# Mamba scan into windowed attention: the last scan slots and the first attention tiles in one written-out order

**Profile.** One profiled execution on the slowest core, in us unless ns is written; L12 is line 12 of the kernel. 1 busy time (PEld: TensorE's weight loads), 2 busy tenths in 40 slices (PEclk: granted clock), 3 DMA queues, 4 the chain that ended last, 5 costly groups with the idle time before them and its releaser, 6 DMA issues.

```text
span 397.6 us, 6648 instructions; the slowest of 8 cores (393.7 to 397.6 us)
## 1 busy us (share of the span) xinstructions
PE 345.6 (87%) x2388; PEld 282.2 (71%) x2388; DVE 292.8 (74%) x826; ACT 215.4 (54%) x478; POOL 176.2 (44%) x153
## 2 busy tenths in 40 slices
PE   7797988899957996899999789898899999889982
PEld 4576666588747874678878579787678877579881
DVE  3676868478867474789988867887789998846674
ACT  1578557466621122468679656335568778553330
POOL 2212665165583277166687404016348678202030
PEclk9989899899996698699999999999899999899995
DMA  7800015000000000410000440023000000000001
GB/s 172 321 2 1 2 42 169 2 1 2 1 0 2 0 2 0 158 66 0 2 2 20 136 159 13 2 80 143 0 2 1 2 2 21 2 2 13 2 0 66
DMA packets 4902, 16.02 MB, mean 40 GB/s; under 512 B 646, under 2 KB 2054, under 8 KB 4358
## 3 DMA queue, kind: packets, MB, share of 16 engines
q1 hardware_dynamic: 4870, 15.60, 12.0%
HBM read 14.29 MB, written 0.66 MB: 38 GB/s over the span
## 4 chain that ended last, share of the span: by engine, by line
PE 40%; DVE 28%; POOL 10%; ACT 10%; issue 8%; DMA 2%; POOLq 0%; SPq 0%; DVEq 0%; ACTq 0%
PE psum L395 6%; DVE Pm L1555 5%; PE psum L397 5%; PE psum L396 5%; PE psum L1403 5%; POOL rnk L1643 4%; PE psum L1374 3%; PE psum L579 3%; POOL rk L1646 3%; DVE cacc L874 2%; DMA stage<-w_in 2%; PE psum L1331 2%; DVE gg L1875 2%; ACT ggT_hi L1846 1%; DVE ss L1317 1%
## 5 line engine op out<-in xcount | busy, mean ns | idle before, releaser
L1467 ACT ACTIVATE Pm<-Pm,nb,s8q 128x256 f32<-128x256 f32 x80 | 47.3, 593 | 27.0 <-DVE nb L1560 27.0
L1631 POOL TENSOR_TENSOR t<-t 128x512 f32<-128x512 f32 x11 | 14.2, 1291 | 44.8 <-DVE t L1312 44.8
L395 PE MATMUL psum<-hnT_hi,w_hi 128*128 128x384 f32 (+3 forms) x88 | 28.4, 322 | 4.8 <-DVE hnT_lo L1757 4.8
L395 PE MATMUL psum<-wqkv_hi,hT_hi 128*128 128x512 f32 x64 | 28.9, 452 | 0.9 <-DVE kT_lo L1537 0.7
L1555 DVE CUSTOM_DVE_ANT_0 Pm<-psum,mask_sets 128x256 f32<-128x256 f32 x80 | 29.1, 421 | 0.0
L874 DVE SCALAR_TENSOR_TENSOR cacc<-convx,msm,cacc 128x256 f32<-128x256 f32 x36 | 25.9, 722 | 3.5 <-ACT cacc L695 2.6
L1846 ACT ACTIVATE ggT_hi<-gg 128x384 fp32r<-128x384 f32 (+3 forms) x24 | 11.4, 473 | 30.6 <-DVE gg L1875 30.6
L447 PE MATMUL psum<-idle_data,ones 128*64 128x256 f32 x98 | 25.2, 414 | 2.5 <-DVE ones L1046 2.2
L396 PE MATMUL psum<-hnT_lo,w_hi 128*128 128x384 f32 (+3 forms) x88 | 27.2, 309 | 0.0
L397 PE MATMUL psum<-hnT_hi,w_lo 128*128 128x384 f32 (+3 forms) x88 | 27.1, 307 | 0.0
L396 PE MATMUL psum<-wqkv_lo,hT_hi 128*128 128x512 f32 x64 | 26.6, 416 | 0.0
(11 more groups left out here) (245 smaller groups left out, 1156.0 us busy)
## 6 DMA issues: line engine op xcount, KB each, us to landing
stage<-wqkv SPq DMA_DIRECT2D x2, 1536.0 KB, 8.6
stage<-w SPq DMA_DIRECT2D x2, 1386.0 KB, 8.3
tab<-rot SPq DMA_DIRECT2D x2, 768.0 KB, 11.3
stage<-w SPq DMA_DIRECT2D x2, 768.0 KB, 9.7
stage<-w_in SPq DMA_DIRECT2D x2, 612.0 KB, 8.0
xin<-x_in SPq DMA_DIRECT2D x4, 256.0 KB, 8.8
stage<-wo SPq DMA_DIRECT2D x2, 512.0 KB, 9.4
stage<-w_out SPq DMA_DIRECT2D x1, 512.0 KB, 8.8
```

The lines of the kernel that those rows point to most:

```text
L395: pe.matmul(dst, hi_w, hi_x, start=start, stop=False, skip_group_check=True)
L1467: last = act.activation(Pm[:, at, :, :], Pm[:, at, :, :], ACT.Exp, bias=nb[:, head:head + 1], scale=s8q[:, head:head + 1], accum_out=rs[:, ...
L1631: gp.tensor_tensor(t1[:, 1, :], t1[:, 1, :], t2[:, 1, :], ALU.add).then_inc(a_ksum, 1)
```

**Timings so far.**

- time, median of 3 runs: 402.74 us (399.02 to 417.14)
- the profiled execution: time, span of its slowest core: 399.41 us, 397.6 us
- busy in the span: PE, DVE, ACT, POOL: 345.6, 292.8, 215.4, 176.2 us
- chain that ended last, by engine: PE 40%, DVE 28%, POOL 10%, ACT 10%, issue 8%
- mean granted TensorE clock, die 0 and die 1: 0.946, 0.939

**Reference program.**

```python
def mamba(x):                                  # x is already layer-normalised
    xn = x * rsqrt(mean(x * x) + 1e-6) * norm_scale
    gate, ssm_in, dt_raw, B, C = split(xn @ w_in)
    h = silu(conv4(ssm_in) + conv_bias)
    dt = softplus(dt_raw + dt_bias)
    states = scan(exp(-exp(A_log) * dt), B * dt * h)      # over the tokens, 8 heads, 64 states
    return x + ((states . C) * silu(gate)) @ w_out

def layer(x):                                  # twice
    q, k, v = split(shift_token(x) @ wqkv)     # the second half of the features comes from the token before
    q, k = rotary_xpos(l2norm(q) * q_scale, l2norm(k) * k_scale)
    x = x + local_attention(8 * q, k, v) @ wo  # blocks of 128 queries on their own and the block before
    h = layernorm(shift_token(x))
    a, g = split(h @ w1 + b1)
    return x + (a * gelu(g)) @ w2 + b2

x = x + layernorm(mamba(layernorm(x)))         # x1, kept for the last line
y = layernorm(x)
for l in range(2): y = layer(y)
out = x + layernorm(y)
```

**Modification.** The slots now run to slot 5 (on DVE to slot 4); the rest of the scan (tiles 6 and 7), the tails, and the first key and query tile (KV0 = 2, Q0 = 3) stand in one order for each engine. The tails go as (2, 3), (4, 5), (6,) and (7,): the first two before attention, the last two inside steps 3 to 5 of the first layer, together with the gating and output projection of tile 7. A tail's x1 no longer has its mean taken off before the sum; POOL keeps mean times rstd in `shifts`, and ACT subtracts it in the second layer. X is made by ACT, not DVE. wqkv is split in slots 2 to 4, and wo there too, not behind the scan. In an attention step ACT copies the reciprocals, and the transposes for tile i + 2 go ahead of those for the sums. Buffers change places, and the loads of w1 and w2 no longer wait for the tails.

```diff
 # PE, behind the slots
-            for s in SLOTS[:-1]:
+            for s in SLOTS[:-2]:
                 slot(s)
-            from_state(TILES - 1, (TILES - 1) // MT % 2, (TILES - 1) % MT)
-            gated_transpose(TILES - 2)
-            pe.wait_ge(m_X, 1)
-            pe.wait_ge(m_M, ONE + TILES - NSTATE)
-            pe.wait_ge(m_yi, ONE + TILES - NSTATE)
-            first_transposes(pe, 0)
-            within(TILES - 1)
-            pe.wait_ge(a_wlo, KD)
-            project_k(pe, 0, KV0)
-            project_out(TILES - 2)
-            gated_transpose(TILES - 1)
-            pe.wait_ge(m_sgate, MT * (MG - 1))
-            project_v(pe, 0, KV0)
-            project_q(pe, 0, Q0)
-            project_out(TILES - 1)
-            transpose_k(pe, 0, KV0)
-            keep_busy(pe, 4, 3)
-            project_k(pe, 0, Q0)
-            project_v(pe, 0, Q0)
-            pe.wait_ge(m_X, 2)
-            transpose_h(pe, 0, Q0 + 1, bank=6)
-            keep_busy(pe, 4, 10)
-            transpose_k(pe, 0, Q0)
-            transpose_q(pe, 0, Q0)
+            i = TILES - 1
+            small_sums(i, i // MT % 2, i % MT, True)
+            h_tokens(i, i // MT % 2, i % MT)
+            pe.wait_ge(a_wlo, KD + 1)
+            project_k(pe, 0, KV0, bank=6)
+            decay_sums(i)
+            from_state(i - 1, (i - 1) // MT % 2, (i - 1) % MT)
+            gated_transpose(pe, i - 2)
+            within(i - 1)
+            project_k(pe, 0, Q0)
+            from_state(i, i // MT % 2, i % MT)
+            project_out(pe, i - 2)
+            project_q(pe, 0, Q0)
+            gated_transpose(pe, i - 1)
+            project_v(pe, 0, KV0)
+            transpose_k(pe, 0, KV0, bank=6)
+            within(i)
+            project_out(pe, i - 1)
+            project_v(pe, 0, Q0)
+            keep_busy(pe, 2, 4)
+            transpose_k(pe, 0, Q0)
+            keep_busy(pe, 2, 3)
+            pe.wait_ge(m_X, 2)
+            transpose_h(pe, 0, Q0 + 1, bank=6, keys_out=KV0)
+            transpose_q(pe, 0, Q0)
+            keep_busy(pe, 2, 3)
 # PE, slot
+                if s == TILES - 3:
+                    pe.wait_ge(m_sgate, MT * (MG - 1))
+                    pe.wait_ge(m_X, 1)
+                    transpose_h(pe, 0, KV0, bank=6)
+                    transpose_h(pe, 0, Q0, bank=7)
 # the tails, for all engines
+        TAILS = ((2, 3), (4, 5), (6,), (7,))
+        def tail_statistics(ve, u):
+            ve.wait_ge(m_r, ONE + TAILS[u - 1][-1] - NSTATE + 1)
...
+            statistics(ve, [r[i // MT % 2][:, i % MT, :] for i in TAILS[u - 1]], r_norm, r_bn, r_mv, r_var, 2 * u - 1, columns(u))
+        def tail_sum(ve, u):
+            ve.wait_ge(r_rstd, 2 * u - 1)
+            for i in TAILS[u - 1]:
+                last = ve.scalar_tensor_tensor(xin[:, i, :], r[i // MT % 2][:, i % MT, :], r_norm[3][:, i % MT:i % MT + 1], xin[:, i, :],
+                                               ALU.mult, ALU.add)
+            last.then_inc(m_x1, 1)
+        def tail_x1_statistics(ve, u):
...
+        def tail_x(act, u):
+            t = columns(u)
+            act.wait_ge(m_norm, 2 * u - 1)
+            act.activation(x1_shift[:, t], x1_shift[:, t], ACT.Copy, scale=-1.0).then_inc(m_norm, 1)
+            act.wait_ge(m_norm, 2 * u)
+            for i in TAILS[u - 1]:
+                last = act.activation(X[:, i, :], xin[:, i, :], ACT.Identity, bias=x1_shift[:, i % MT:i % MT + 1],
+                                      scale=x1_norm[3][:, i % MT:i % MT + 1])
+            last.then_inc(m_X, 1)
+        def tail_r_norm(gp, u):
+            layer_norm(gp, r_norm, r_var, r_rstd, 2 * u - 1, columns(u))
+            gp.wait_ge(r_rstd, 2 * u - 1)
+            gp.tensor_tensor(shifts[:, TAILS[u - 1][0]:TAILS[u - 1][-1] + 1], r_norm[1][:, columns(u), 0], r_norm[3][:, columns(u)], ALU.mult)
+        def tail_norm(gp, u):
...
 # ACT, slot: the splits
+                    convolved(g, g % 2, s == 2)     # s == 2: attention_weights_hi(act, 0, c) behind c = 0 and c = 1
-                if s == TILES - 3:
-                    for piece in range(KD):
-                        attention_weights_hi(act, 0, piece)
+                if s == 2:
+                    attention_weights_hi(act, 0, KD)
 # DVE, slot (before: piece 1 in slot 6, piece 0 on POOL, wo behind the scan)
+                if s == 3:
+                    attention_weights_lo(ve, 0, 1)
+                if s == 4:
+                    attention_weights_lo(ve, 0, KD)
...
+                if s == 4:
+                    tail_statistics(ve, 1)
+                    tail_sum(ve, 1)
+                if s == 2:
+                    attention_weights_lo(ve, 0, 0)
+                    tables(ve, 0, 0)
+                    tables(ve, 0, 1)
 # DVE, behind slot 4: the last slots, KV0 and Q0 (the lines that change order most)
+            i = TILES - 2
+            weighted(i, i // MT % 2, i % MT)
+            tail_x1_statistics(ve, 1)
...
+            rotate(ve, 0, KV0, 1, bank=6)
...
+            norms(ve, 0, KV0, 1)
+            gated_lo(ve, i - 2)
+            scanned(i - 1)
+            ve.wait_ge(a_ksum, 1)
+            rotate(ve, 0, Q0, 1)
+            from_state(i)
+            residual(ve, i - 2)
+            ve.wait_ge(a_rnk, 1)
+            norms(ve, 0, Q0, 1)
+            tail_statistics(ve, MG - 2)
+            rotate(ve, 0, Q0, 0)
+            gated_lo(ve, i - 1)
+            norms(ve, 0, Q0, 0)
+            tail_sum(ve, MG - 2)
+            scanned(i)
+            tail_x1_statistics(ve, MG - 2)
+            residual(ve, i - 1)
+            keys_lo(ve, 0, KV0, bank=6)
+            keys_lo(ve, 0, Q0)
+            shifted_lo(ve, 0, Q0 + 1, bank=6)
+            queries_lo(ve, 0, Q0)
 # POOL, behind slot 5
-            gated(TILES - 1)
-            rotated_k(gp, 0, KV0)
-            scaled_k(gp, 0, KV0)
-            tail_x1(MG - 2)
-            rotated_q(gp, 0, Q0)
-            layer_norm(x1_norm, r_var, r_rstd, 2 * MG - 4)
-            layer_norm(r_norm, r_var, r_rstd, 2 * MG - 3)
-            scale_q(gp, 0, Q0)
-            tail_x1(MG - 1)
-            rotated_k(gp, 0, Q0)
-            layer_norm(x1_norm, r_var, r_rstd, 2 * MG - 2)
-            scaled_k(gp, 0, Q0)
+            rotated_k(gp, 0, KV0, rk)
+            gated(TILES - 2)
+            scaled_k(gp, 0, KV0, rk)
+            rotated_k(gp, 0, Q0)
+            tail_r_norm(gp, 2)
+            gp.wait_ge(a_kTp, 1)
+            scaled_k(gp, 0, Q0)
+            rotated_q(gp, 0, Q0)
+            tail_norm(gp, MG - 2)
+            scale_q(gp, 0, Q0)
+            gated(TILES - 1)
 # attention step: PE
+                if l == 0 and first:
+                    gated_transpose(pe, TILES - 1)      # behind scores(i, 1)
+                    project_out(pe, TILES - 1)          # behind project_v of tile i + 1
...
-                spread_sums(pe, l, i)
-                weigh_v(i, 1)
                 if i + 2 < TILES:
                     transpose_h(pe, l, i + 2, keys_out=i + 1)
+                spread_sums(pe, l, i)
+                weigh_v(i, 1)
 # attention step: ACT
+            def sums_out(i):
+                act.wait_ge(a_rinv, qn(l, i) + 1)
+                act.activation(rinvs[:], rinv[:].unsqueeze(2).broadcast_to([P, H, DH]), ACT.Copy).then_inc(a_rinvs, 1)
+                if Q0 < i < Q0 + 4:
+                    ffn_weights_hi(i - Q0 - 1)          # ahead of exps(i, 0); before: behind keys_hi
+                if l == 0 and Q0 < i < Q0 + 3:
+                    tail_x(act, i - Q0 + 2)
+                if l == LAYERS - 1:
...
+                    unshifted(i)
 # attention step: DVE
-                ve.wait_ge(a_rinv, n + 1)
-                ve.tensor_copy(rinvs[:], rinv[:].unsqueeze(2).broadcast_to([P, H, DH])).then_inc(a_rinvs, 1)
+                if l == 0 and Q0 < i < Q0 + 3:
+                    tail_sum(ve, i - Q0 + 2)            # ahead of rotate of tile i + 1
+                    tail_x1_statistics(ve, i - Q0 + 2)  # ahead of probs(i, 0)
-                normalise(i)
                 if i + 2 < TILES:
                     shifted_lo(ve, l, i + 2)
+                normalise(i)
+                if l == 0 and i < Q0 + 2:
+                    tail_statistics(ve, i - Q0 + 3)
 # attention step: POOL
+                if l == 0 and Q0 + 1 < i < Q0 + 4:
+                    tail_norm(gp, i - Q0 + 1)           # ahead of scale_q
+                if l == 0 and i < Q0 + 3:
+                    tail_r_norm(gp, i - Q0 + 2)
```

More of the change, by code:

```diff
@@ L173, in program @@
             idle_data = mb("idle_data", [P, 2 * P])
+            act_fence = mb("act_fence", [P, 1])
+            ms = [mb(f"ms{b}", [P, MT]) for b in range(2)]
+            rms = [mb(f"rms{b}", [P, MT]) for b in range(2)]
+            sgate0 = mb("sgate0", [P, MT, DI])
+            Btok = [mb(f"Btok{b}", [P, MT, NS]) for b in range(2)]
+            BdtT0 = mb("BdtT0", [BDT, MW])
+            r = [mb(f"r{b}", [P, MT, D]) for b in range(2)]
```

(171 more changed lines are left out.)

169 lines of the change are left out of this document (72 added, 97 removed).

**Forecast.** The prediction took the stretch from 110 to 160 us to be bound by latency, a serial chain of waits: 14 us gained there, 2 us given back, about -12 us from 399.41 us, so 387 us, range 378 to 396.

**After the run.** New time over old: 0.9597, so faster.

The kernel took 384.18 us (median of 4 runs, 382.97 to 385.67) against 402.15 us for the kernel before. The ratio is 0.9597, 95% interval 0.9564 to 0.9629: faster by 4.0%, about 16 us. The profiled execution took 384.24 us; its slowest core spans 382.5 us, where the one before spanned 397.6 us.

What follows compares the result with a forecast made beforehand.

Steps and rivals of the forecast that it cites:

- 2 us given back: Estimated loss: splits on ACT and DVE in slots 2 to 4, tails and last output projection inside attention steps 3 to 5.
- What bounds the stretch: From 110 to 160 us: latency, not one engine; a serial chain of waits through POOL's residual sums and key norm.
- the overlap: Key projections start while the last scan slots run; part of the stretch's gain, given no size of its own.
- Tails off the chain: Tails of tiles 6 and 7 leave the chain before the first scores; POOL's additions alone are 2 x 1.25 us there.
- The clock: TensorE's granted clock, 0.79 and 0.85 from 110 to 160 us; at full clock PE would need about 32 us.
- The term of 14 us: Gain in the stretch from 110 to 160 us: 12 us if close to PE's 38.1 us, taken as 14 with full clock.
- The floor taken for the stretch: PE's own busy time from 110 to 160 us: 38.1 us of 50, about 32 at full clock.
- The weight splits moved to earlier slots: Three splits moved to earlier slots, listed with the stretch's gain; their work in slots 2 to 4 counted among 2 us given back.
- The reciprocals' copy: 1.53 us on DVE in an attention step, beside the POOL and PE chain; moving it gives almost nothing.
- The other side: Engines wait for each other in the last scan slots, three attention steps lengthen by 3 us each: about 408 us; slower 0.05.

**Why the prediction was right, and where its sizes were off.**

The forecast was 387 us, faster, from a gain of 14 us in the stretch between the last scan slots and the first scores, less 2 us given back. Measured were 384.18 us, a gain of about 16 us. The direction held and the time lay in the range, but both terms were too small: the gain in the stretch by about 9 us, the giving back by about 6. They partly cancelled, so that the sum came this close is in part luck.

**What bounds the stretch.** It was said to be latency and not one engine: POOL's sums and key norms one behind the other, every engine partly idle, the clock down. The traces and runs bear this out. From the small sums of the last scan tile to the first scores the old kernel took 49.15 us and the new one 26.5 us. But for the first 0.7 us of it, PE was busy for 36.18 of 48.50 us before and for 25.08 of 25.80 us after.

**The main cause is the overlap**: the projections, rotations and norms of the first key and query tile run between the pieces of the last scan slots, so that waits of the scan and waits of the attention fill each other. With these tiles put back behind the scan, and all else as after, the kernel took 395.33 us, 11.1 us more; in the traces 9.0 us of it stand at the end of attention step 6. With the tails of tiles 6 and 7 ahead of the first softmax in both, the overlap was still worth 5.7 us (394.24 against 388.51). With overlap and tails both undone the kernel took 394.24 us, still 1.8% less than the old one: that share has other parts of the new order as its cause. The traces show one that may count, a wait of PE of 3.96 us behind the first tail, which is gone there; how the share divides is not shown.

**Tails off the chain.** The prediction named this first: the tails of tiles 6 and 7 (the layer norms and the sum behind the scan) leave the chain to the first scores. Alone it gains nothing that can be told: with the first tiles behind the scan, the kernel took 394.24 us with the late tails ahead of the softmax and 395.33 us with them inside the attention steps. With the overlap they are worth 4.3 us (388.51 against 384.18). In the traces the first exponentials start 8.3 us later with the tails ahead of them, and 6.3 us without the overlap, while the two steps that no longer carry a tail give back 5.0 us in either case.

**The clock.** The stretch was to lose 12 us at the clock as it was, and 2 more for a clock that rises. Twelve small matmuls placed in PE's gaps of the old kernel, and nothing else, held the granted clock at 1.00 through the last slots and gave 395.96 us, 0.7 to 2.0% less. So the clock is a real part of the cost of waiting; how it divides from the order cannot be said, as the new order holds the clock by being busy.

**The term of 14 us was mis-sized.** The floor taken for the stretch was PE's own busy time, 38.1 of 50 us, or 32 us at full clock, and the gain was set at 14, between the 12 and the 18 that these leave. The stretch from the small sums of the last scan tile lost 22.65 us. By PE's own time, an estimate from the two traces: its idle time fell from 12.3 to 0.7 us, which is the 12 us of the forecast; the clock gave back 6.5 us and not 2, as 36.18 us busy at a mean clock of 0.82 are 29.7 us of full-speed work; and PE's work in the stretch, which the floor took as fixed, fell by another 4.6 us, to 25.08 us at 1.00. About 4 us of that can be named: the last output projection with its transposes moved into step 3 (2.1 us), the transposes of the first X moved into slot 5 (0.8), and there are 20 fill-in matmuls for 26 (1.1).

**The 2 us given back were mis-sized as well,** and not where they were put. They were to pay for the weight splits in slots 2 to 4 and for the tails and the last output projection inside attention steps 3 to 5. Slots 2 to 4 took 41.3 us before and 41.0 after, so nothing was lost there, and step 3, which took the output projection in, became 0.9 us shorter. The profiles show 8.4 us elsewhere: 3.6 us ahead of the small sums of the last scan tile (2.4 of them already at the head of slot 2, and 1.6 in slot 5; on the mean of the eight cores it is 2.4 us in all) and 2.4 us in each of steps 4 and 5, which carry a tail. Of the 1.6 us in slot 5, 0.8 are the transposes that moved there, and 0.6 also come when the splits alone are moved in the old kernel. PE's work in those steps is the same; with the transposes for the tile after next put back behind those for the sums in each step, PE's wait for the tail's X fell from 1.50 to 0.53 us and each step got shorter by about 1 us of the 2.4; another 0.9 us is lost ahead of that, where DVE has the tail's own pieces. What costs 2.4 us by slot 2 was not tried.

**Splits and copy.** The weight splits moved to earlier slots were counted in the list of what the change does to the stretch; made alone in the old kernel they gave 400.78 us, a ratio of 0.9995. The reciprocals' copy on ACT was forecast to give almost nothing. The traces agree, though no run has it alone: step 6 went from 14.2 to 13.9 us, and all from step 7 on took 178.3 us before and 178.5 after, with five such copies moved in the second layer.

**The other side.** Waits between engines in the written-out order and three steps longer by 3 us each would have made it slower. Steps 4 and 5 did lengthen, by 2.4 us, but step 3 became 0.9 us shorter, and from the small sums of the last scan tile to the first scores PE waited 0.7 us and not 12.3.

**What to carry to other kernels.**

Where two stages meet and both are chains of short waits, interleave the second stage's first tile with the first stage's last tiles on every engine, in one order; that was worth more here than any piece of work taken off the chain. Take work off the chain after that, and look at where it lands: the late tails were worth some 3 to 4 us with the overlap, nothing that could be told without it, and cost 2.4 us in each step that took them in. Don't take an engine's busy time in a stretch as its floor: the change may move work out of the stretch, and part of that time may be a low clock: here the two were 4.6 and 6.5 us.

**What the runs showed of the hardware.**

Twelve matmuls that compute nothing (3.67 us for eight and 1.94 us for four) made the kernel before faster by about 5 us. In that kernel PE sat idle for 3.96 us in slot 6, and then the 16 products of a tile took 3.65 us where they take 1.97 us in the slot ahead: the granted clock was 0.69 from 118 to 130 us and 0.50, its lower level of 1.2 GHz, from 130 to 136. With the gap filled they take 1.97 us. The Trainium skill, "TensorE: Matmul & The Clock Gate", Part 1, says that the throttled state is the default and that activity releases it; the trace agrees, with 0.61 to 0.76 granted from 115 to 130 us on the eight cores without the filling and 1.00 on all of them with it. Filling that overshoots can cost what it wins: 16 matmuls in the first gap alone took 7.12 us, held the scan up by about 3 us and gave a ratio of 1.0003; the clock fell again behind 130 us there, at 0.62, so the run does not tell the two apart.
